# Cross-attention on one core: joining the two key tiles' partial maxima on VectorE before they are turned on TensorE

## The edit

The partial maxima of the two key tiles are reduced on VectorE, element by element, from `tops` (2 x 64) to `tops_joined` (64), as a new task in the beat of a group's last pair, behind that pair's maximum and ahead of the other tasks of the beat. TensorE then turns one tile of 128x64 instead of two, and the reduction of the turned rows reads 128 columns instead of 256. `tops` holds one group instead of four, so the first maximum of the next group waits for the join. A new semaphore, `tops_ready`, goes from the join to the turn.

```diff
+DVE_WORK = [("top3", 16), ("add0", 32), ("turn1", 17), ("add1", 33), ("scale1", 18), ("join0", 3), ("back1", 19), ("stats0", 35), ("top0", 4),
+            ("turn2", 21), ("scale2", 22), ("join1", 7), ("back2", 23), ("stats1", 39), ("top1", 8), ("turn3", 25),
+            ("scale3", 26), ("join2", 11), ("back3", 27), ("top2", 12), ("turn0", 13), ("scale0", 14), ("join3", 15), ("back0", 15)]
...
-        tops = sb("tops", [P, GRPS, ST, 64])
+        tops, tops_joined = sb("tops", [P, ST, 64]), sb("tops_joined", [P, GRPS, 64])
...
             def top_turn(b, g):
-                pe.wait_ge(s1_used, PAIRS * b + 4 * (g + 1))
+                pe.wait_ge(tops_ready, GRPS * b + g + 1)
...
-                for st in range(ST):
-                    last = nc.tensor.transpose(turn_bank[0:64, st * P:(st + 1) * P], tops[:, g, st, :], ident[:, :])
-                last.then_inc(mturn_pe, 1)
+                nc.tensor.transpose(turn_bank[0:64, 0:P], tops_joined[:, g, :], ident[:, :]).then_inc(mturn_pe, 1)
...
             def take_max(b, par, i, general):
                 grp, st, pair = pair_at(i)
                 dve.wait_ge(s1_ready, PAIRS * b + i + 1)
+                if i % 4 == 0:
+                    dve.sem_inc(dve_passed)
+                    due(dve, tops_ready, GRPS * b + grp)
...
-                nc.vector.tensor_reduce(tops[:, grp, st, :].rearrange("p (k n) -> p k n", k=2)[:, :, 16 * pair:16 * (pair + 1)],
+                nc.vector.tensor_reduce(tops[:, st, :].rearrange("p (k n) -> p k n", k=2)[:, :, 16 * pair:16 * (pair + 1)],
...
+            def join_tops(b, g):
+                dve.wait_ge(s1_used, PAIRS * b + 4 * (g + 1))
+                dve.sem_inc(dve_passed)
+                due(dve, mturn_pe, GRPS * (b - 1) + g + 1)
+                nc.vector.tensor_reduce(tops_joined[:, g, :], tops[:, :, :].rearrange("p t n -> p n t"), AX.X, ALU.max).then_inc(tops_ready, 1)
...
             def top_rows(b, g):
                 dve.wait_ge(mturn_pe, GRPS * b + g + 1)
                 due(dve, max_rows_ready, GRPS * (b - 1) + g + 1)
-                nc.vector.tensor_reduce(neg_max[:, g, :], turn_bank[0:64, 0:2 * P].rearrange("c (t r) -> c r t", r=32),
+                nc.vector.tensor_reduce(neg_max[:, g, :], turn_bank[0:64, 0:P].rearrange("c (t r) -> c r t", r=32),
                                         AX.X, ALU.max, negate=True).then_inc(top_taken, 1)
```

More of the change, by code:

```diff
@@ L49 @@
             ("c1", -17)]
-DVE_WORK = [("top3", 16), ("add0", 32), ("turn1", 17), ("add1", 33), ("scale1", 18), ("back1", 19), ("stats0", 35), ("top0", 4),
-            ("turn2", 21), ("scale2", 22), ("back2", 23), ("stats1", 39), ("top1", 8), ("turn3", 25),
-            ("scale3", 26), ("back3", 27), ("top2", 12), ("turn0", 13), ("scale0", 14), ("back0", 15)]
+DVE_WORK = [("top3", 16), ("add0", 32), ("turn1", 17), ("add1", 33), ("scale1", 18), ("join0", 3), ("back1", 19), ("stats0", 35), ("top0", 4),
+            ("turn2", 21), ("scale2", 22), ("join1", 7), ("back2", 23), ("stats1", 39), ("top1", 8), ("turn3", 25),
+            ("scale3", 26), ("join2", 11), ("back3", 27), ("top2", 12), ("turn0", 13), ("scale0", 14), ("join3", 15), ("back0", 15)]
 POOL_WORK = [("c1", -16), ("attn0", 16), ("mlow3", 16), ("x0", -15), ("x1", -14), ("bias", 19), ("attn1", 20), ("mlow0", 4),
@@ L214, in build @@
         exp_done, normed_act, attn_high = sem("exp_done"), sem("normed_act"), sem("attn_high")
-        s1_used, top_taken, top_high, max_rows_ready = sem("s1_used"), sem("top_taken"), sem("top_high"), sem("max_rows_ready")
+        s1_used, tops_ready, top_taken = sem("s1_used"), sem("tops_ready"), sem("top_taken")
+        top_high, max_rows_ready = sem("top_high"), sem("max_rows_ready")
         sums_turned, recip_done, attn_scaled, attn_back = (sem(n) for n in ("sums_turned", "recip_done", "attn_scaled", "attn_back"))
@@ L760, in top_rows @@
                 due(dve, max_rows_ready, GRPS * (b - 1) + g + 1)
-                nc.vector.tensor_reduce(neg_max[:, g, :], turn_bank[0:64, 0:2 * P].rearrange("c (t r) -> c r t", r=32),
+                nc.vector.tensor_reduce(neg_max[:, g, :], turn_bank[0:64, 0:P].rearrange("c (t r) -> c r t", r=32),
                                         AX.X, ALU.max, negate=True).then_inc(top_taken, 1)
             def task(name, b, par):
+                if name.startswith("join"):
+                    join_tops(b, int(name[4]))
                 if name.startswith("top"):
```

## What the kernel has to compute

```python
# 16 batches, L = S = 256, H = 512, 32 query heads, 8 key heads, HD = 16
q = hidden_state @ Wq + bq
k = encoder_hidden_state @ Wk + bk
v = encoder_hidden_state @ Wv + bv
scores = jnp.einsum('bkgld,bksd->bkgls', q, k) / sqrt(HD) + mask
attn = jax.nn.softmax(scores, axis=-1)
out = jnp.einsum('bkgls,bksd->bkgld', attn, v)
x = (heads of out side by side) @ Wo + bo + hidden_state
return (x - mean(x)) * rsqrt(var(x) + EPS) * gamma + beta
```

## The kernel as it stood

| what | before |
| --- | --- |
| median of three runs | 667.38 us |
| profiled execution | 659.39 us |
| span of its profile | 657.6 us |
| mean granted clock of TensorE | 0.957 |
| TensorE matmul (PE) busy | 600.0 us, 91%, 3746 instructions |
| VectorE (DVE) busy | 514.4 us, 78%, 691 instructions |
| ScalarE (ACT) busy | 422.8 us, 64% |
| GpSimd (POOL) busy | 345.2 us, 52% |
| share of PE in the chain that ended last | 87% |
| turning of `tops`, line 540, of that chain | 3% |
| maxima into `tops`, line 746 | 256 x 1245 ns; 100.6 us idle before them, 91.6 of it for the scores |

### Profiler output for the unedited kernel

The page is one execution under the profiler, slowest core; times in us unless marked ns, Lnnn a source line. Parts: engine busy times, 40 slices in busy tenths (PEclk is TensorE's granted clock), DMA queues, the critical chain, the costliest instruction groups (busy, mean ns, idle before and its releaser), DMA issues.

```text
span 657.6 us, 12076 instructions
## 1 busy us (share of the span) xinstructions
PE 600.0 (91%) x3746; PEld 323.9 (49%) x3746; DVE 514.4 (78%) x691; ACT 422.8 (64%) x679; POOL 345.2 (52%) x425
## 2 busy tenths in 40 slices
PE   2448899999999999999999999999999999997973
PEld 2435364645555555555555554646455554542412
DVE  2726777888888888888888888888888878888744
ACT  4214667676767677676867677676767676765551
POOL 5314433475565656474664666464755556543343
PEclk9759899999999999999999999999999999997977
DMA  8983726356382726456462817365563827072011
GB/s 310 297 190 117 174 87 176 124 135 188 100 227 75 190 89 170 156 138 193 106 208 81 230 63 177 128 160 171 129 193 94 229 77 183 31 175 76 35 33 64
DMA packets 58177, 95.05 MB, mean 145 GB/s; under 512 B 13728, under 2 KB 36256, under 8 KB 58144
## 3 DMA queue, kind: packets, MB, share of 16 engines
q1 hardware_dynamic: 58144, 94.66, 50.5%
HBM read 64.23 MB, written 29.36 MB: 142 GB/s over the span
## 4 chain that ended last, share of the span: by engine, by line
PE 87%; DMA 4%; DVE 4%; SPq 2%; ACT 2%; issue 1%; POOL 0%; POOLq 0%; DVEq 0%
PE s_pair L495 26%; PE work_bank L473 23%; PE sum_bank L528 19%; PE work_bank L480 16%; PE turn_bank L540 3%; DMA q_stack<-q_scratch 2%; DVE tops L746 2%; DMA biases<-in_b_qkv 1%; ACT probs L645 1%; PE turn_bank L575 1%; DMA q_scratch<-q_parts 0%; DVE wq_l L826 0%; SPq L254 0%; SPq L255 0%; DVE resid L792 0%
## 5 line engine op out<-in xcount | busy, mean ns | idle before, releaser
L746 DVE TRANSPOSE_TENSOR_REDUCE tops<-s_pair 128x32 f32<-128x1024 f32 x256 | 318.7, 1245 | 100.6 <-PE s_pair L495 91.6
L645 ACT ACTIVATE probs<-s_pair 128x1024 f32<-128x1024 f32 x256 | 262.0, 1024 | 174.5 <-PE s_pair L495 171.8
L495 PE MATMUL s_pair<-q_stack,k_stack 50*128 50x512 f32 (+1 forms) x1024 | 194.3, 453 | 26.0 <-DVE tops L746 12.3
L495 PEld LDWEIGHTS s_pair<-q_stack,k_stack 50*128 50x128 f32 (+1 forms) x1024 | 78.5, 187 | 134.7 <-DVE tops L746 85.2
L528 PE MATMUL sum_bank<-probs,v_ones 128*32 128x512 f32 x1024 | 140.0, 619 | 1.1 <-ACT probs L645 1.1
L401 POOL TENSOR_TENSOR attn_l<-attn,attn_h 128x256 fp32r<-128x256 f32 x64 | 47.1, 736 | 76.7 <-ACT attn_h L675 76.7
L473 PE MATMUL work_bank<-xT_h,wq_h 128*128 128x256 f32 x256 | 78.4, 306 | 4.7 <-DVE wq_l L826 4.7
L444 POOL TENSOR_TENSOR resid<-resid,bo_row 128x1024 f32<-128x1024 f32 x16 | 38.0, 2375 | 65.7 <-DMA resid<-in_x 65.7
L473 PE MATMUL work_bank<-xT_l,wq_h 128*128 128x256 f32 x256 | 72.0, 281 | 0.0
L473 PE MATMUL work_bank<-xT_h,wq_l 128*128 128x256 f32 x256 | 71.9, 281 | 0.0
L473 PEld LDWEIGHTS work_bank<-xT_h,wq_h 128*128 128x128 f32 x256 | 49.0, 191 | 27.7 <-issue 27.4
(11 more groups left out here) (75 smaller groups left out, 774.1 us busy)
## 6 DMA issues: line engine op xcount, KB each, us to landing
q_scratch<-q_parts SPq DMA_DIRECT2D x32, 512.0 KB, 3.9
q_stack<-q_scratch SPq DMA_DIRECT2D x64, 256.0 KB, 4.9
c_full<-in_ctx_cols SPq DMA_DIRECT2D x16, 512.0 KB, 5.3
x_full<-in_x_cols SPq DMA_DIRECT2D x16, 512.0 KB, 5.9
q_stack<-q_scratch SPq DMA_DIRECT2D x64, 128.0 KB, 5.7
resid<-in_x SPq DMA_DIRECT2D x16, 512.0 KB, 4.7
out_y<-normed SPq DMA_DIRECT2D x15, 512.0 KB, 5.8
k_scratch<-k_parts SPq DMA_DIRECT2D x16, 256.0 KB, 2.1
```

The lines of the kernel that those rows point to most:

```text
L495: last = nc.tensor.matmul(dst[:, h, :], k_stack[par][r, grp, st * P:(st + 1) * P], q_stack[par][r, GROUPS * grp + 2 * pair:GROUPS * grp + ...
L645: nc.scalar.activation(probs[:, 2 * (i % 4):2 * (i % 4) + 2, :], s2_pair[:, :, :], ACT.Exp).then_inc(exp_done, 1)
L746: nc.vector.tensor_reduce(tops[:, grp, st, :].rearrange("p (k n) -> p k n", k=2)[:, :, 16 * pair:16 * (pair + 1)], s1_pair[:, :, :].rearra ...
```

## Forecast, written ahead of the run

The prediction took TensorE as the bound, 91% of the span. Over 16 batches, +11.2 us in late beats and -3.8 us in the others made about +7 us on 667.4, hence 674 us, range 664 to 681.

## Timing with the edit

Change in run time: +2.8%.

The kernel with the change took 684.06 us, the median of four runs (682.83 to 684.53), beside 664.88 us for the kernel before (662.34 to 668.49): a ratio of 1.0281, with a 95% interval of 1.0218 to 1.0345. It is 19.2 us slower. (The 667.38 us ahead of the prediction are the median of the first three of these four runs of before.) The predicted way was right, but the time lies 3 us above the range, and the rise is more than twice the 7 us forecast.

The account below looks back on a forecast made before the run.

Parts of the forecast that it names:

- the second turn is worth 0.11 to 0.13 us: On TensorE: dropping one of two turns saves 0.11 to 0.13 us each of 64 times, 7 to 8 us if all usable.
- the saving is worth nothing: Beats of groups 0 and 1: VectorE's maximum ends late, slack 0.06 us or less, so ending the turns earlier buys nothing.
- The join costs VectorE 0.3 to 0.4 us there: Late beats of groups 0 and 1: reduction about 0.24 us plus its wait; two beats lose 0.35 us, +11.2 us in all.
- What VectorE gets in addition: Beats of groups 0 and 1: whatever work VectorE gets in addition is TensorE's loss; 0.3 to 0.4 us, for the join.
- Two beats gain 0.12 us each: Beats of groups 2 and 3: VectorE's idle time about holds the join, so the saved turn counts, 32 x 0.12 = -3.8 us.
- The maximum over the turned rows: On VectorE: this maximum, now half as long, saves about 0.13 us in a place where VectorE mostly idles.
- The other side: Join slips into VectorE's waits, TensorE keeps all 64 savings: 667.4 - 7.5 = 660 us; chance 0.07 for over 1% faster.

## Review

### Why the prediction had the direction right and the size wrong

The main cause of the slowdown: a batch runs in sixteen beats with one maximum each, four to a group. In two of them, behind the last maxima of groups 0 and 1, VectorE was already late with the maximum that hands the single buffer `s1_pair` back to TensorE, since the norm statistics stand in front of it. The join and a new wait made it 0.65 us later each time. TensorE, which is the bound, then stood idle for 0.71 us, and the beat grew from 2.04 to 2.68 us. Over the whole trace, without the first two batches and the last, these beats add up to 17.3 us more than before, beside the 19.2 us measured. In the first two batches, where no residual additions and norm statistics are due yet, the same work left these beats at 1.95 to 1.97 us. With the same work and only the statistics done a beat earlier, the kernel took 665.07 us, 1.4 us more than the 663.64 of the kernel before measured beside it: what costs is the place, not the work.

- *TensorE bounds the kernel, and the second turn is worth 0.11 to 0.13 us.* Right: one turn holds it for 0.23 us, two for 0.34.
- *In the beats of groups 0 and 1 the saving is worth nothing, since VectorE is late there; in the two others it counts, 3.8 us in all.* Right as a mechanism. With one turn and no join, the second key tile's maxima left out, the kernel took 659.04 us, 4.6 us less than before. With all 64 turns shortened usefully it would have been 7 us.
- *The join costs VectorE 0.3 to 0.4 us there, and TensorE all of it; 0.35 us, 11.2 us in all.* The mechanism was right, the term too small. The join took 0.29 us, not 0.24. It waits for the maximum before it and so starts 1.41 us after that one's start; a task without that wait starts after 1.18, which is 0.07 us before the maximum's end. The prediction counted the wait from the end on (0.16 us), missed these 0.07, and of its 0.3 to 0.4 us took 0.35. From maximum to maximum the join cost 0.46 us. With the join alone added to the kernel before, its result unread, the kernel took 679.31 us, 15.7 us more.
- *"What VectorE gets in addition" is the join.* This is the step that failed. The diff gives VectorE a second thing: a wait for `tops_ready` at each group's first maximum, with a semaphore increment to part it from the first wait. The prediction does not name it and put it at nothing, without a reason; its condition is met long before. It put the maximum 0.19 us later. Taking both the wait and its increment out, by keeping `tops` for all four groups, gave 672.58 us, 8.9 us above the kernel before measured beside it, where the change had 19.2. So about 10 us hang on it (8 by the ratios), and without it the rise would have been near the 7 us forecast: that is what put the time above the range.
- *Two beats gain 0.12 us each, 3.8 us in all.* True without that wait: with it gone these beats shrink from 2.00 to 1.89 us. In the change they are 2.04 us: the first maximum starts 0.73 us behind its scores instead of 0.54, takes 1.25, and TensorE goes on 0.06 us later. That eats the 0.11 us saved, and 0.04 more. So the wait costs twice, once in the late beats and once where the saving should have counted.
- *The maximum over the turned rows saves VectorE about 0.13 us where it mostly idles.* Right: it took 0.24 us instead of 0.38, and behind it VectorE waited 0.43 us for the next scores instead of 0.30.
- *The other side, that VectorE takes the join in idle time and TensorE keeps all savings, 660 us.* It did not come about, and the run with the statistics moved shows what it lacked: with the join in idle time the time was only level with before (665.07 beside 663.64 us), since the new wait still held all four of these beats at 2.04 us.

That TensorE's turn now depends on the join played no part that shows: the turn starts 0.68 us behind its scores in both kernels, and the unread join, on which no turn depends, cost 15.7 us by itself.

On the price of waits and semaphores the Trainium skill, page "VectorE: DVE Perf Modes", section "The DRAIN you can't avoid", reports that eight chained copies took the same 13.88 us with a semaphore after each as with one after the last. The same page of the Trainium skill, section "Rules for kernel authors", advises to "Minimize op *count*, not sems". In this kernel the measurement differs: one semaphore increment of its own in front of a group's first maximum, with no operation and no wait added, gave a ratio of 1.0066 (1.0033 to 1.0099). The measurement decides: on a stretch where the engine is late, such an increment and a wait on the engine's own last result are costs to be counted.

### What to carry to other kernels

Before moving work from the bounding engine to one with 20% idle time, look at the beat in which it lands: an engine that is idle on average can be the one that ends the wait there, and then every added tenth of a microsecond counts in full, while the saving on the other side buys nothing. Read every wait that a diff adds, and every semaphore increment put between two waits, as an instruction with a price, those that are always met too, above all in a loop and in front of the instruction that hands back a single buffer; one more copy of a small tile (`tops` for four groups instead of one) can take such a wait away. If the work has to be there, move something else out of that beat: here the statistics could go a beat earlier, and the kernel was back within 0.2% of before (interval 0.9987 to 1.0054).

### What the runs showed of the hardware that was not expected

A semaphore increment that is an instruction of its own, put in front of a VectorE instruction, delays it though it waits for nothing new. In the ten batches that this kernel runs as a loop the delay is 0.12 us: with the increment alone the next maximum started 0.22 to 0.24 us behind the aggregation's start instead of 0.11, and the kernel took 667.10 us; with increment and a wait that is already met 665.82; without them 663.07. In the batches written out before and behind the loop, the same increment costs only 0.04 to 0.05 us (0.14 to 0.15 instead of 0.09 to 0.10). Where TensorE's scores release the maximum, it is much the same in the loop: with increment and wait 0.66 us from the scores' start to the maximum's (363.36 - 362.70), for 0.54 without. In the change itself the two figures of the loop are larger, 0.30 and 0.73 us, while outside it its pair takes the same 0.14 to 0.15 us. What differs in the loop is that the counts waited for depend on the loop's variable; that this is the reason was not tried.

The Trainium skill, page "Perfetto Trace Analysis", section "Per-engine timelines", states that a VectorE instruction is pushed into a wait queue, so that the sequencer can decode the next, while a sequencer-only instruction holds the sequencer through its own wait. The trace agrees with that order: the increment in front of the join comes 0.03 us behind the maximum's end (352.06), and the join's own 0.12 us behind it. In front of the group's first maximum, the increment (0.02 us) and the wait behind it (0.04 us) stand between the aggregation and the maximum, with 0.17 us around them in which nothing waits that the profile shows.

Three ways in which a VectorE instruction follows another can be told apart in these traces. One that doesn't need the result starts 0.07 us before the end shown of the one ahead: 1.18 us behind the start of a maximum of 1.25 us. One that waits for the result and has no increment of its own starts 0.04 us behind that end, as the scaling behind the reciprocal in the kernel before:

```profile
337.85 0.20 DVE L775 RECIPROCAL recip<-sums_t 128x16 f32<-128x16 f32 x1
338.09 0.42 DVE L777 TENSOR_TENSOR attn_t<-sums_t,recip 128x256 f32<-128x256 f32 x1
```

One that waits for it and has an increment between its two waits, as the join and the aggregation have, starts 0.15 us behind it. So the 0.23 us between 1.18 and 1.41 are not the wait alone: about half goes with the wait, the other half with the increment. This compares different instructions; the join without its increment was not run.
